# Rotary attention with the scores made twice, four heads in 32-row strips and the batches interleaved

## The chip, the cores and the metric

The kernel runs on one core of one Trainium2 chip. The metric is the device time of one execution in microseconds (us), the median of several executions. TensorE is written PE (its weight loads PEld), VectorE DVE, ScalarE ACT, GpSimd POOL and SyncE SP.

## The reference

The program computes two transformer layers on x of 4 batches x 512 rows x 256 columns, all float32. Only the last attention of the second layer is touched. There it is `x = x + attn(layernorm(x))` with 16 heads of 16 columns:

```
q, k, v = (proj(Wq), proj(Wk), proj(Wv))
cos, sin = _rope_tables(S, dh)
q = _apply_rope(q, cos, sin)
k = _apply_rope(k, cos, sin)
scores = jnp.einsum('bhqd,bhkd->bhqk', q, k) / math.sqrt(dh)
causal = jnp.tril(jnp.ones((S, S), dtype=bool))
scores = jnp.where(causal, scores, jnp.finfo(jnp.float32).min)
probs = jax.nn.softmax(scores, axis=-1).astype(v.dtype)
attn = jnp.einsum('bhqk,bhkd->bhqd', probs, v)
attn = attn.transpose(0, 2, 1, 3).reshape(B, S, D)
return jnp.einsum('bsi,oi->bso', attn, Wo)
```

## The kernel before

Eight stages run one after another, each in a block of its own with a barrier between them: a wide attention, a small feed-forward, a differential attention, the feed-forward again, a "splat" attention, a mixture of experts (moe), the rotary attention (`rope`), and the moe again. x stays in on-chip memory. Only the rope stage is changed; differential and splat keep `build_small_attention`, which builds the rope stage too before the change.

Its rope stage loops over the four batches, and one batch ends before the next begins (only the layernorm of the next is made early). For a batch it goes through two parts.

Preparation: rows are transposed (`x_normed_T`) and projected to q, k and v (L948); DVE rotates q and k (`drain_rotated`, L1227 to L1234); `split` (L1288 to L1296) cuts each float32 value into three bfloat16 parts and lays eight products of parts side by side, so that a bfloat16 product over 128 rows gives the float32 score; `make_stack` (L956) transposes these for each of 16 heads, with 32 copies out of PSUM on ACT and DVE (L1104, L1305).

Cells: a cell is one head and one tile of 128 queries, 64 in a batch, 128, 256, 384 or 512 keys wide. In each, PE makes the scores (L1003) and adds the mask (L1005), DVE takes the row maximum (L1310), ACT makes exp(score - maximum) and its row sum (L1116, two instructions), PE transposes the probabilities (L1014), ACT or DVE copies them out (L1092, L1094), and after each four heads PE multiplies them with v in four 32-column strips (L1025), transposes back (L1035) and DVE divides by the sum. The transposes of a cell come LAG = 4 cells after its scores. A batch ends with the output projection (L1079) and the addition to x. The order on every engine is the written order of the code; engines meet at semaphores only.

## Time and profile before

| | |
|---|---|
| median of three runs | 4137.73 us (4134.15 to 4139.4) |
| the profiled execution | 4142.54 us, its span 4140.9 us |
| mean granted PE clock | 0.912 of full speed |
| PE busy over the span | 83% |
| DVE, ACT, POOL busy | 57%, 40%, 16% |
| rope stage within the span | about 3111 to 3542 us |

Busy is the time in which an engine has an instruction in flight; matmuls are pipelined, so PE busy is no measure of PE at its peak. The granted clock has two levels, 1.0 (2.4 GHz) and 0.5 (1.2 GHz); a number between them is a mean over a stretch. A float32 matmul of the program shows as two MATMUL records and two LDWEIGHTS records, a bfloat16 matmul or a transpose as one of each.

### The profile page before, as it was taken

What the parts mean: (1) busy time and instruction counts of PE and PEld (TensorE: products, weight loads), DVE (VectorE), ACT (ScalarE), POOL (GpSimd) and SP (SyncE); (2) the same over time, 40 slices, a digit from 0 to 9 for tenths busy, and PEclk for the clock granted to TensorE, in tenths of its full rate; (3) what the DMA queues carried; (4) which work ended last, traced back from release to release, by engine and by line L of the source; (5) the groups of instructions that cost most, each with busy time, mean ns of one, the idle gap of its engine ahead of it and who ended that gap; (6) DMA issues with size and microseconds to landing.
All of it is one profiled execution on the core that took longest, in us unless ns stands there. A gap on an engine that the chain in (4) does not pass through costs nothing. (4 is left out here: it accounts for less than half of the span.)

```text
span 4140.9 us, 58182 instructions
## 1 busy us (share of the span) xinstructions
PE 3419.5 (83%) x17932; PEld 2077.1 (50%) x18036; DVE 2365.6 (57%) x5760; ACT 1637.8 (40%) x4696; POOL 666.1 (16%) x1752
## 2 busy tenths in 40 slices
PE   8999999976676776557777778899996777799998
PEld 5656565644443444244545545444444555444444
DVE  4444444554867868468779795333336666533333
ACT  2333333321856758028577583100005666210000
POOL 0000000010635437105143342000000000000000
PEclk9999999986977878569899998999998999999999
DMA  2111111100000000010000001122110000112211
GB/s 67 49 34 46 40 46 40 46 25 11 2 2 2 2 2 1 5 39 2 2 2 1 2 2 49 16 43 43 31 13 12 1 0 0 49 20 42 43 31 31
DMA packets 33275, 92.03 MB, mean 22 GB/s; under 512 B 4708, under 2 KB 9956, under 8 KB 30440
## 3 DMA queue, kind: packets, MB, share of 16 engines
q1 hardware_dynamic: 29928, 80.43, 8.2%
q0 software_dynamic: 3072, 8.39, 0.7%
q8 instruction: 117, 1.92, 0.2%
q14 instruction: 158, 1.29, 0.1%
HBM read 69.93 MB, written 2.10 MB: 17 GB/s over the span
## 5 line engine op out<-in xcount | busy, mean ns | idle before, releaser
L1829 ACT ACTIVATE moe_silu<-bank 128x512 f32<-128x512 f32 x64 | 38.3, 598 | 738.9 <-PE bank L1724 738.9
L1116 ACT ACTIVATE differential_probs<-bank,differential_neg_max 128x128 f32<-128x128 f32 (+3 forms) x512 | 269.6, 540 | 70.6 <-DVE differential_neg_max L1310 68.0
L1005 PE MATMUL bank<-causal,ident_bf 128*128 128x128 bf16 x1280 | 280.3, 229 | 19.0 <-ACT rope_probs L1116 5.6
L696 DVE COPY big_pT<-bank 128x128 f32<-128x128 f32 (+3 forms) x256 | 125.8, 491 | 290.0 <-PE bank L546 288.9
L1116 ACT ACTIVATE splat_probs<-bank,splat_neg_max 128x128 f32<-128x128 f32 (+3 forms) x512 | 270.8, 545 | 42.0 <-DVE splat_neg_max L1310 40.4
L639 ACT ACTIVATE big_probs<-bank,big_neg_max 128x128 f32<-128x128 f32 (+3 forms) x256 | 134.5, 528 | 336.2 <-DVE big_neg_max L683 336.2
L523 PE MATMUL bank<-x_normed_T,big_w 128*128 128x512 f32 x512 | 250.6, 614 | 0.0
L1310 DVE TENSOR_REDUCE differential_neg_max<-bank 128x1 f32<-128x128 f32 (+3 forms) x512 | 226.0, 483 | 37.4 <-PE bank L1005 35.6
L1310 DVE TENSOR_REDUCE splat_neg_max<-bank 128x1 f32<-128x128 f32 (+3 forms) x512 | 225.8, 482 | 35.7 <-PE bank L1005 35.2
L1717 PE MATMUL bank<-moe_xeT,moe_w 128*128 128x512 f32 x512 | 236.8, 605 | 0.0
L1014 PE MATMUL bank<-ident,differential_probs 128*128 128x128 f32 x640 | 144.3, 332 | 95.7 <-DVE differential_probs L1316 95.5
L1982 DVE SCALAR_TENSOR_TENSOR x_resid<-bank,moe_share,x_resid 128x256 f32<-128x256 f32 x256 | 106.2, 477 | 180.2 <-PE bank L1762 180.2
L1424 POOL TENSOR_TENSOR splat_inv<-splat_total,minus_one 128x1 f32<-128x1 f32 x256 | 141.7, 554 | 418.7 <-ACT splat_probs L1116 417.5
L1424 POOL TENSOR_TENSOR differential_inv<-differential_total,minus_one 128x1 f32<-128x1 f32 x256 | 142.6, 557 | 275.9 <-ACT differential_probs L1116 274.8
L1961 DVE TENSOR_TENSOR moe_hT<-bank,moe_silu 128x512 f32<-128x512 f32 x64 | 44.3, 692 | 244.0 <-ACT moe_silu L1829 244.0
L1014 PE MATMUL bank<-ident,splat_probs 128*128 128x128 f32 x640 | 122.9, 291 | 67.8 <-DVE splat_probs L1316 67.8
L535 PE MATMUL bank<-big_kT,big_qT 128*128 128x128 f32 (+3 forms) x512 | 176.9, 441 | 0.0
L554 PE MATMUL bank<-big_pT,big_v 128*128 128x512 f32 (+3 forms) x512 | 156.6, 450 | 20.9 <-DVE big_pT L696 20.9
L750 POOL DMA_DIRECT2D big_wo<-in_big_wo x64 | 35.0, 547 | 790.4 <-PE bank L563 790.1
L1717 PEld LDWEIGHTS bank<-moe_xeT,moe_w 128*128 128x128 f32 x512 | 92.0, 189 | 139.6 <-issue 139.6
L1003 PE MATMUL bank<-differential_k_stack,differential_q_stack 128*128 128x128 bf16 (+3 forms) x476 | 135.0, 333 | 27.7 <-ACT differential_probs L1116 22.9
L1761 PE MATMUL bank<-moe_w,moe_hT 128*128 128x256 f32 x512 | 153.6, 381 | 2.7 <-DVE moe_tailT L1973 2.7
(354 smaller groups left out, 8039.9 us busy)
## 6 DMA issues: line engine op xcount, KB each, us to landing
big_w<-in_big_w SPq DMA_DIRECT2D x64, 449.0 KB, 3.2
moe_w<-in_moe_w SPq DMA_DIRECT2D x16, 1248.0 KB, 5.7
moe_rep<-moe_softT SPq DMA_DIRECT2D x128, 128.0 KB
big_wo<-in_big_wo POOLq DMA_DIRECT2D x64, 128.0 KB, 2.3
moe_sw<-in_moe_shared SPq DMA_DIRECT2D x2, 1088.0 KB, 5.8
x_resid<-in_x SPq DMA_DIRECT2D x1, 2048.0 KB, 8.4
out<-x_resid SPq DMA_DIRECT2D x1, 2048.0 KB, 7.5
splat_pT<-in_splat_pos SPq DMA_DIRECT2D x1, 1024.0 KB, 7.4
```

The lines of the kernel that those rows point to most:

```text
L523: last = nc.tensor.matmul(c.bank[:, (QV, K)[part], :], cols(k), c.xnT[:, k, :], start=(k == 0), stop=(k == KD - 1))
L535: nc.tensor.matmul(c.bank[:, bank, 0:width], qT[:, slot, i * P:width], kT[:, slot, 0:width], start=True, stop=False)
L554: mm = nc.tensor.matmul(c.bank[:, OTB, j * P:T], v[:, slot, j, :], pT[:, slot, j, j * P:T], start=(j == 0), stop=(j == NT - 1))
L639: nc.scalar.activation(probs[:, i, 0:width], c.bank[:, S0 + i % 2, 0:width], ACT.Exp, bias=neg_max[:, slot, i:i + 1], accum_out=total[:, s ...
L1003: nc.tensor.matmul(c.bank[:, bank, 0:width], stack[q][:, h, i * P:width], stack[k][:, h, 0:width], start=(first == 0), stop=False)
L1005: nc.tensor.matmul(c.bank[:, bank, i * P:width], c.ident_bf[:, :], c.causal[:, :], start=False, stop=True).then_inc(s_filled[m].sem, 1)
L1014: last = nc.tensor.transpose(c.bank[:, T_BANKS[n % len(T_BANKS)], j * P:(j + 1) * P], probs[0][:, n % (LAG + 1), j * P:(j + 1) * P], c.ide ...
L1116: nc.scalar.activation(probs[m][:, n % (LAG + 1), 0:width], c.bank[:, 2 * m + n % DEEP, 0:width], ACT.Exp, bias=neg_max[m][:, n:n + 1], ac ...
L1310: nc.vector.tensor_reduce(neg_max[m][:, n:n + 1], c.bank[:, 2 * m + n % DEEP, 0:(n % NT + 1) * P], axis=AX.X, op=ALU.max, negate=True).the ...
L1424: nc.gpsimd.tensor_tensor(inv[:, n:n + 1], total[1][:, n:n + 1], c.minus_one[:, :], ALU.pow)\
L1717: nc.tensor.matmul(c.bank[:, bank, :], cols(e, "w1", start=k * W1 + (i + 1) * P, n=P), xeT[:, u % 2, k, :], start=(k == 0), stop=False)
L1761: nc.tensor.matmul(out, hT[:, u % 2, t * P:(t + 1) * P], cols(e, "down"), start=True, stop=False)
```

## The change

`build_strips` builds the rope stage in place of `build_small_attention`. The splitting and the stacks are gone. A group of four heads is transposed at once: head j of the group lies in rows 32j to 32j+31 of `q_strip` and `k_strip`, with 16 rows of data. Work is cut in lanes, twelve for a group (192 in all): lane kind 0, 1 or 2 for each of the four heads. A lane is one PSUM bank of one head's scores: kind 0 is 512 columns, kind 1 is 384 and 128, kind 2 is 256.

For each lane PE makes the scores in float32 from one 32-row strip (`scores`), and DVE adds a mask and takes the row maximum in one instruction, which the listing shows as two (`maxima`, "ISA"); the maximum goes to column 16 of the head in `q_rows`, where k has -1. After all twelve lanes of a group the strip with the maximum in it is transposed once more (`q2 strip`), and 18 slots after its scores (E_LAG) a lane's scores are made again, keys by queries and with the maximum already taken off (`shifted_scores`, 17 rows). `hide_future` adds the mask to them by bfloat16 matmuls of 32 columns, four or eight to a lane. ACT makes the exponentials straight into `pT`, with no row sum, since v has columns of ones that give it. So no probabilities are transposed or copied. All else that PE fills is an entry of `plan` with a slot number; a slot is one lane on each engine, and slots run on over the four batches, so the preparation of a batch lies among the lanes of the one before. POOL sets up the buffers at the start, and SP loads the mask strips in 16 transfers behind the six loads of before. The loop over batches is gone, the code is written out.

```diff
+S_BANKS, E_BANKS, M_BANKS = (0, 1, 2), (3, 4, 5), (6, 7)
+LANES = 12
+QUERY_LANES = (((3, 0),), ((2, 0), (0, 3 * P)), ((1, 0),))
+KEY_LANES = (((0, 0),), ((1, 0), (3, 3 * P)), ((2, 0),))
+LANE_AT = (0, T, 2 * T)
+LANE_WIDTH = (T, T, T // 2)
+KEY_AT = (0, T, 2 * T, T + 3 * P)
+LIVE = 2 * T + T // 2
...
+    span = LANES * maps
+    lanes = units * LANES
+    E_LAG = span + 6
+    V_LAG = LANES + E_LAG + 2
+    ROWS_LAG = V_LAG + 2
+    RMS_LAG = ROWS_LAG + 5
+    OUT_LAG = ROWS_LAG + (8 if kind == "differential" else 2)
...
+    MOMENTS, NORMED, FIRST_T, PROJECT = (-44, -42, -38, -34) if not two else (-60, -57, -52, -48)
+    wide = lambda n: range(n * NT // 512)
...
+    for b in range(B):
+        start = batch_slot(b)
+        plan += [(start + FIRST_T + k, "xT", b, k) for k in range(KD)]
+        at = start + PROJECT
+        for what, n in (("q", QH), ("k", KH), ("v", VH)):
+            for part in wide(n):
+                plan.append((at, what, b, part))
+                at += 2
+        for g in range(NG):
+            first = start + g * span
+            plan.append((first - 9, "q strip", b, g))
+            plan += [(first - 7 + 2 * i, f"k strip {i}", b, g) for i in range(maps)]
+            plan.append((first + span + 4, "q2 strip", b, g))
+        out = (per_batch * (b + 1) - 1) * LANES + OUT_LAG
+        for at in range(per_batch):
+            u = b * per_batch + at
+            plan += [(u * LANES + V_LAG, "values", b, at), (u * LANES + ROWS_LAG, "rows", b, at)]
+        plan += [(out + k, "oT", b, k) for k in range(KD)]
+        plan += [(out + 2 + half, "y", b, half) for half in range(2)]
+    plan.sort(key=lambda f: f[0])
...
+    def owner(what):
+        if what in ("q", "k", "rows", "y") or what == "v" and kind == "differential":
+            return "vector"
+        return "scalar"
...
+        q_rows = sb("q_rows", [P, 2, NT, H1, STRIP])
+        k_rows = sb("k_rows", [P, 2, NT, STEP + H1 * STRIP])
+        v_rows = sb("v_rows", [P, 2, NT, VH // DH1, STRIP])
...
+        def _(sp):
+            for n in loads:
+                sp.dma_start(held[n][:], ins[f"{kind}_{n}"]).then_inc(loaded[n].sem, 16)
+            for j in range(HG):
+                for part in range(NT):
+                    sp.dma_start(future[STRIP * j:STRIP * (j + 1), part, :], c.causal[STRIP * part:STRIP * (part + 1), :])\
+                      .then_inc(future_loaded.sem, 16)
...
+            def fill(what, b, part):
+                n = number[what, b, part]
+                bank = m_bank(n)
+                if n >= 2:
+                    wait_drained(pe, *plan[n - 2][1:])
...
+            def scores(lane):
+                u, lane_kind, j = unit_of(lane)
+                b, g, m = group_of(u)
+                if lane % span == 0:
+                    wait_drained(pe, f"k strip {maps - 1}", b, g)
+                if lane >= len(S_BANKS):
+                    after(pe, max_ready, lane - len(S_BANKS) + 1)
+                rows = slice(STRIP * j, STRIP * j + STEP * m + dk)
+                s = b * NG + g
+                for i, at in QUERY_LANES[lane_kind]:
+                    last = nc.tensor.matmul(c.bank[:, S_BANKS[lane % len(S_BANKS)], at:at + (i + 1) * P],
+                                            q_strip[rows, s % 2, i * P:(i + 1) * P], k_strip[m][rows, s % 3, 0:(i + 1) * P],
+                                            start=True, stop=True)
+                last.then_inc(s_filled.sem, 1)
+            def shifted_scores(lane):
+                u, lane_kind, j = unit_of(lane)
+                b, g, m = group_of(u)
+                if lane % span == 0:
+                    wait_drained(pe, "q2 strip", b, g)
+                if lane >= len(E_BANKS):
+                    after(pe, exp_done, lane - len(E_BANKS) + 1)
+                rows = slice(STRIP * j, STRIP * j + STEP * m + dk + 1)
+                s = b * NG + g
+                for i, at in KEY_LANES[lane_kind]:
+                    nc.tensor.matmul(c.bank[:, E_BANKS[lane % len(E_BANKS)], at:at + T - i * P],
+                                     k_strip[m][rows, s % 3, i * P:(i + 1) * P], q2_strip[rows, s % 2, i * P:T],
+                                     start=(at == 0), stop=False, skip_group_check=True)
+            def hide_future(lane):
+                u, lane_kind, j = unit_of(lane)
+                rows = slice(STRIP * j, STRIP * (j + 1))
+                for i, at in KEY_LANES[lane_kind]:
+                    for part in range(NT):
+                        first = at + part * STRIP
+                        last = nc.tensor.matmul(c.bank[:, E_BANKS[lane % len(E_BANKS)], first:first + STRIP],
+                                                future[rows, part, :], eye[rows, :],
+                                                start=False, stop=True, skip_group_check=True)
+                last.then_inc(e_filled.sem, 1)
+            def values(bank, b, part):
+                u = b * per_batch + part
+                g = part // maps
+                after(pe, exp_done, LANES * (u + 1))
+                for i in range(NT):
+                    for j in range(HG):
+                        last = nc.tensor.matmul(bank[STRIP * j:STRIP * (j + 1), i * P:T],
+                                                v_rows[:, b % 2, i, (g * HG + j) // kv_repeat, :],
+                                                pT[:, u % 2, j, KEY_AT[i]:KEY_AT[i] + T - i * P],
+                                                start=(i == 0), stop=(i == NT - 1))
+                return last
...
+            after(pe, zeroed, 4)
+            after(pe, eye_ready, 1)
+            after(pe, future_loaded, future_loaded.per)
+            for slot in range(first_slot, last_slot + 1):
+                if 0 <= slot < lanes:
+                    scores(slot)
+                if 0 <= slot - E_LAG < lanes:
+                    shifted_scores(slot - E_LAG)
+                if 0 <= slot - E_LAG - 1 < lanes:
+                    hide_future(slot - E_LAG - 1)
+                for f in due(slot):
+                    fill(*f)
...
+            def exponentials(lane):
+                u, lane_kind, j = unit_of(lane)
+                after(act, e_filled, lane + 1)
+                if u >= 2 and lane % LANES == 0:
+                    after(act, m_filled, number[("values", *divmod(u - 2, per_batch))] + 1)
+                width = LANE_WIDTH[lane_kind]
+                nc.scalar.activation(pT[:, u % 2, j, LANE_AT[lane_kind]:LANE_AT[lane_kind] + width],
+                                     c.bank[:, E_BANKS[lane % len(E_BANKS)], 0:width], ACT.Exp).then_inc(exp_done.sem, 1)
...
+            def maxima(lane):
+                u, lane_kind, j = unit_of(lane)
+                b, g, m = group_of(u)
+                after(dve, s_filled, lane + 1)
+                bank = c.bank[:, S_BANKS[lane % len(S_BANKS)], :]
+                for i, at in QUERY_LANES[lane_kind]:
+                    width = (i + 1) * P
+                    column = STEP * m + dk
+                    last = nc.vector.tensor_tensor_reduce(added[:, lane % len(S_BANKS), at:at + width], bank[:, at:at + width], mask[:, T - width:T],
+                                                          1.0, -3e38, ALU.add, ALU.max,
+                                                          q_rows[:, b % 2, i, g * HG + j, column:column + 1])
+                last.then_inc(max_ready.sem, 1)
+            def finish(bank, b, part, n):
+                g, m = divmod(part, maps)
+                rows = bank.rearrange("p (t h d) -> p t h d", t=NT, d=STRIP)
+                link(nc.vector.reciprocal(row_inv[:, :, :], rows[:, :, :, DH1]))
...
+            for slot in range(first_slot, last_slot + 1):
+                if 0 <= slot < lanes:
+                    maxima(slot)
+                for b in range(B):
+                    if slot == batch_slot(b) + MOMENTS:
+                        norm.moments(dve, b)
+                    if slot == batch_slot(b) + NORMED:
+                        if b:
+                            after(dve, m_filled, number["xT", b - 1, KD - 1] + 1)
+                        norm.rows(dve, b)
...
+        def _(pool):
+            nc.gpsimd.memset(mask[:, :], 0.0).then_inc(mask_filled.sem, 1)
+            nc.gpsimd.memset(q_rows[:, :, :, :, :], 0.0).then_inc(zeroed.sem, 1)
+            nc.gpsimd.memset(k_rows[:, :, :, :], 0.0).then_inc(zeroed.sem, 1)
+            nc.gpsimd.memset(v_rows[:, :, :, :, DH1:STRIP], 1.0).then_inc(zeroed.sem, 1)
...
                 build_moe(c, ins)
+            elif stage in ('rope',):
+                build_strips(c, stage, ins)
             else:
```

Two places in the order of instructions. On PE before, this is the turn from one group of four heads to the next (`rope_k_stack`, `rope_q_stack` are the bfloat16 operands):

```order
L1025 MATMUL bank<-rope_pT,rope_v_rows 32x512 x3
L994 REGISTER_ALU
L1003 MATMUL bank<-rope_k_stack,rope_q_stack 128x384 [waits small_exp0_done]
L1005 MATMUL bank<-causal,ident_bf 128x128
L1014 MATMUL bank<-ident,rope_probs 128x128 [waits small_copied_scalar,small_exp0_done]
L1014 MATMUL bank<-ident,rope_probs 128x128 x2
L1025 MATMUL bank<-rope_pT,rope_v_rows 32x384 x4
L994 REGISTER_ALU
L1003 MATMUL bank<-rope_k_stack,rope_q_stack 128x512 [waits small_exp0_done]
L1005 MATMUL bank<-causal,ident_bf 128x128
```

and this is PE after the change, at the same turn (L1702 `scores`, L1718 `shifted_scores`, L1729 `hide_future`, L1741 `values`):

```order
L1702 MATMUL bank<-rope_k_strip,rope_q_strip 128x384 [waits strip_max_ready]
L1702 MATMUL bank<-rope_k_strip,rope_q_strip 128x128
L1718 MATMUL bank<-rope_q_strip,rope_k_strip 128x512 [waits strip_exp_done]
L1729 MATMUL bank<-rope_eye,rope_future 128x32 x4
L1702 MATMUL bank<-rope_k_strip,rope_q_strip 128x256 [waits strip_max_ready]
L1718 MATMUL bank<-rope_q_strip,rope_k_strip 128x512 [waits strip_exp_done]
L1729 MATMUL bank<-rope_eye,rope_future 128x32 x4
L1741 MATMUL bank<-rope_pT,rope_v_rows 32x512 [waits strip_exp_done,strip_m_drained_scalar]
L1741 MATMUL bank<-rope_pT,rope_v_rows 32x512 x3
L1741 MATMUL bank<-rope_pT,rope_v_rows 32x384 x4
L1741 MATMUL bank<-rope_pT,rope_v_rows 32x256 x4
L1741 MATMUL bank<-rope_pT,rope_v_rows 32x128 x4
```

In every slot PE now has one lane's scores, another's shifted scores and a third's mask, in three different strips of rows, and v is multiplied in one piece. On DVE before, the lanes of maxima alternate with copies of probabilities (L1094):

```order
L1310 TENSOR_REDUCE rope_neg_max<-bank 128x1 [waits small_s0_filled]
L1094 COPY rope_pT<-bank 128x128 [waits small_t_filled]
L1310 TENSOR_REDUCE rope_neg_max<-bank 128x1 [waits small_s0_filled]
L1094 COPY rope_pT<-bank 128x2x128 [waits small_t_filled]
L1310 TENSOR_REDUCE rope_neg_max<-bank 128x1 [waits small_s0_filled]
```

and after the change DVE has this at the end of a group (L1887 the maxima; L1896 and L1902 divide a finished group):

```order
L1887 ISA rope_added,rope_q_rows<-bank,rope_mask 128x384 [waits strip_s_filled]
L1887 ISA rope_q_rows 128x1
L1887 ISA rope_added,rope_q_rows<-bank,rope_mask 128x128
L1887 ISA rope_q_rows 128x1
L1887 ISA rope_added,rope_q_rows<-bank,rope_mask 128x256 [waits strip_s_filled]
L1896 RECIPROCAL rope_row_inv<-bank 128x16 [waits strip_m_filled]
L1902 TENSOR_TENSOR rope_attn<-bank,rope_row_inv 128x4x64 [waits small_chain]
```

The copies are gone, and each maximum has a second instruction that writes one column.

## Rows read from the trace of the kernel before

**Rows 1.** Windows: first batch's two parts, the stage; busy PE, PEld, DVE, ACT, POOL, clock.

```profile
3125.00:3158.00 33.00, 24.11 (x176) 19.46 (x174) 27.95 (x72) 13.57 (x26) 0.00 (x0) 0.83 0.01 1
3158.00:3222.00 64.00, 51.41 (x424) 30.41 (x432) 42.41 (x116) 50.67 (x164) 1.01 (x1) 0.97 0.01 1
3111.00:3545.00 434.00, 322.55 (x2528) 216.05 (x2560) 297.24 (x799) 270.80 (x780) 5.75 (x7) 0.93 0.01 4
```

**Rows 2.** Timeline, start and end of the stage: start us, us, engine, instructions.

```profile
3111.15 0.33 SPq L930 DMA_DIRECT2D rope_wq<-in_rope_wq  x1
3111.53 0.43 SPq L930 DMA_DIRECT2D rope_wk<-in_rope_wk  x1
3121.85 1.57 PEld L224 LDWEIGHTS bank<-ident,x_normed 128*128 128x128 f32 x8 [13.08 <-DVE x_normed L210]
...
3542.08 0.33 SPq L1589 DMA_DIRECT2D moe_gate<-in_moe_gate  x1
```

**Rows 3.** Timeline, preparation of a batch, DVE and PE.

```profile
3128.32 0.29 DVE L1227 TENSOR_TENSOR rope_turned<-bank,rope_cos 128x128 f32<-128x128 f32 x1 [6.52 <-PE bank L948]
3130.82 0.29 DVE L1227 TENSOR_TENSOR rope_turned<-bank,rope_cos 128x128 f32<-128x128 f32 x1
3130.11 3.43 PEld L948 LDWEIGHTS bank<-rope_wk,x_normed_T 128*128 128x128 f32 x16
3158.05 0.23 PE L1003 MATMUL bank<-rope_k_stack,rope_q_stack 128*128 128x128 bf16 x1 [0.80 <-DVE rope_k_stack L1305]
```

**Rows 4.** Timeline, ScalarE at the start of the cells.

```profile
3158.97 0.19 ACT L1116 ACTIVATION_READ_ACCUMULATOR rope_probs<-bank,rope_neg_max 128x1 f32 x1
3159.06 0.47 ACT L1116 ACTIVATE rope_probs<-bank,rope_neg_max 128x256 f32<-128x256 f32 x1
3223.68 1.07 ACT L1152 COPY x_normed_T<-bank 128x512 f32<-128x512 f32 x2 [2.21 <-PE bank L1070]
```

**Rows 5.** Timeline of a moe stage, PE: full-array matmuls and two 64-row strips.

```profile
3704.57 0.19 PEld L1707 LDWEIGHTS bank<-moe_xeT,moe_w 128*128 128x128 f32 x1 [0.24 <-issue]
3705.00 0.19 PEld L1707 LDWEIGHTS bank<-moe_xeT,moe_w 128*128 128x128 f32 x1 [0.24 <-issue]
3700.85 1.13 PE L1724 MATMUL bank<-moe_awT,moe_w 64*128 64x512 f32 x4
3701.91 1.97 PE L1732 MATMUL bank<-moe_xeT,moe_w 128*112 128x512 f32 x4
```

**Rows 6.** Timeline, PE, probabilities times v in four 32-column strips.

```profile
3189.82 1.07 PE L1025 MATMUL bank<-rope_pT,rope_v_rows 128*32 128x512 f32 x8 [0.61 <-ACT rope_pT L1092]
```

**Rows 7.** Timeline, PE, bfloat16 weight loads and float32 transposes.

```profile
3150.22 0.23 PEld L956 LDWEIGHTS bank<-ident_bf,rope_pT 128*128 128x128 bf16 x4 [0.26 <-ACT rope_q_stack L1104]
3228.36 1.04 PE L224 MATMUL bank<-ident,x_normed 128*128 128x128 f32 x8
```

**Rows 8.** VectorE: a timeline row, then groups by shape (busy us, mean ns).

```profile
3262.21 1.68 DVE L1310 TENSOR_REDUCE rope_neg_max<-bank 128x1 f32<-128x128 f32 x4 [0.38 <-PE bank L1005]
L1310 DVE TENSOR_REDUCE rope_neg_max<-bank 128x1 f32<-128x256 f32 x64 | 26.5, 414 | 0.0
L1982 DVE SCALAR_TENSOR_TENSOR x_resid<-bank,moe_share,x_resid 128x256 f32<-128x256 f32 x256 | 106.2, 477 | 180.2 <-PE bank L1762 180.2
```

**Rows 9.** GpSimd groups at the start of the program: busy us, mean ns.

```profile
L164 POOL MEMSET ident<- 128x128 f32 x1 | 0.2, 205 | 0.3 <-POOLq L2170 0.3
```

**Rows 10.** Windows with PE at either clock: two in differential, two in rope.

```profile
1132.00:1142.50 10.50, 6.95 (x68) 3.94 (x65) 8.09 (x23) 7.05 (x27) 7.01 (x19) 1.00 0.01 2
1142.60:1163.00 20.40, 15.27 (x77) 8.68 (x79) 10.58 (x23) 12.00 (x39) 9.48 (x24) 0.50 0.00 0
3176.90:3180.30 3.40, 0.78 (x7) 0.61 (x7) 2.28 (x12) 1.40 (x5) 1.01 (x1) 1.00 0.00 0
3180.30:3183.70 3.40, 3.40 (x19) 2.65 (x18) 3.36 (x10) 1.37 (x4) 0.00 (x0) 0.50 0.01 2
```

**Rows 11.** Timeline, the end of the last batch.

```profile
3530.90 2.36 PE L1025 MATMUL bank<-rope_pT,rope_v_rows 128*32 128x512 f32 x32 [0.75 <-ACT rope_pT L1092]
```

312 lines of the change are left out of this document (309 added, 3 removed).

## The prediction

> **What bounds the kernel now.** I read the windows by stage first: the rope stage takes about 431 us, from its first load at 3111.15 to the first load of the next stage at 3542.08 [rows 2]. Nothing outside it changes, so the prediction is that stage's new length. Over the stage no engine is full: of 434 us PE is busy 323, DVE 297, ACT 271 [rows 1]. The windows of one batch say why: it is two parts with different limits. Preparation takes 33 us with DVE busy 28 of them, while PE waits for rotated and split parts; the cells take 64 us with ACT busy 51 and PE 51 [rows 1]. A batch (108 us, a quarter of 431) is their sum and some 10 us for the output, because nothing of the next batch's preparation lies in the cells of this one. After the change all of it is interleaved, so the question is no longer which part waits for what, but which engine has most work in total.
>
> **ScalarE** loses the row sums and the copies of probabilities. Two copies of 512 columns take 1.07 us, 0.48 from one to the next [rows 4]. An exponential of 512 columns without a row sum should go at that pace, and one of 256 at about 0.27: 4 x (0.48 + 0.48 + 0.27) = 4.9 us for a group of four heads. With 22 copies a batch at 0.5 it is 7.7 us a group, 16 groups: 123 us. ACT is out of the question as a bound.
>
> **VectorE.** Per head before, four maxima over 1280 columns run in 1.68 us back to back [rows 8]. The new instruction has two tensor inputs and an accumulator; the trace has none like it. The nearest row is the scalar-tensor-tensor, 477 ns for 256 columns against 414 for the plain maximum [rows 8], so I add 0.06 to each of four: 1.92 us. The second instruction I price by ScalarE's accumulator read, which moves the next instruction back by 0.09 us (3158.97 to 3159.06) [rows 4]: 0.36. Together 2.3 us a head, 146 us for 64 heads. Bounds: 1.68 (nothing added) and 3.4 (both inputs read one after the other, 108 and 218 us). Rotation stays, 2.5 us a part by the two starts 3128.32 and 3130.82 [rows 3], 16 parts: 40 us. Norms, divisions and additions to x stay; they are some 16 operations of 256 columns a batch, at the 0.41 of a maximum of that width [rows 8], and a dozen small ones: 7.5 us, 30 for four. The splits, the stacks and the copies of probabilities go. DVE: about 216 us, bounds 178 and 288.
>
> **TensorE, lanes.** A full-array float32 matmul of 512 columns is two passes, 0.43 us each by the starts 3704.57 and 3705.00 [rows 5], 0.85 together. The float32 scores of a head are 1280 columns, twice over now: 4.3 us, where bfloat16 needed a quarter for one. If strips ran one after another, this alone would be 273 us. But the trace shows strips side by side. Two matmuls in 64-row strips, four passes, take 1.06 us to the next line (3700.85 to 3701.91) where four full passes take 1.71 [rows 5]; four 32-column strips, eight passes, take 1.07 us from the first start to the last end, where 3.4 would be serial [rows 6]. Neither is a 32-row strip, but both strips of rows and strips of 32 are there. I take it that a matmul waits only for the strip that it uses, and that matmuls start in the order written. Then a slot's scores and shifted scores start together; the mask of a lane must wait for the shifted scores of the slot ahead, and the next scores use that mask's strip. Two slots take one matmul and one mask. The mask is four or eight bfloat16 weight loads of 128 columns at 0.057 each (four in 0.23) [rows 7]: 0.23, or 0.45 in kind 1. So a slot is (0.85 + 0.23)/2 = 0.54 us for kind 0, (0.85 + 0.45)/2 = 0.65 for kind 1, (0.43 + 0.23)/2 = 0.33 for kind 2, and a group 4 x 1.52 = 6.1 us.
>
> The Trainium skill, "TensorE: Matmul & The Clock Gate", Part 3, says that matmuls are strictly first in, first out in start and end. By that rule a group's lanes are the 6.1 us above; with strips that overtake each other they would be 5.2. Rows here do not decide it.
>
> **TensorE, the rest.** Per batch: q, k and v are 48 passes at 3.43/16 = 0.214 us [rows 3], 10.3 us; the output projection 16 passes, 3.4; four times values at 2.36 (32 passes at a group's end) [rows 11], 9.4; 80 transposes at 0.107 (eight in 1.04, of which 0.3 is the end of the last) [rows 7], 8.6. Sum 31.7 us. Each of the 30 fills of a batch goes from 32-row strips to the full array and back: at 3700.85 the strips' 1.06 us is 0.2 above their two passes of 0.43 [rows 5], and I take 0.3 us for both ways, 9 us. A group's share is 40.7/4 = 10.2 us, and 1 us for fills that wait until both streams are through. With the lanes: 17.3 us, 277 us for 16 groups. This is more than DVE's 216, so **PE becomes the bound**.
>
> **Start and end.** POOL now clears about 11,000 columns before anything starts; 128 take 205 ns [rows 9], most of it fixed, so at a nanosecond a column it is some 9 us (bounds 3 and 17). SP issues 22 loads at 0.43 [rows 2], the last at +9.5, landed at +12. Before, the first transposes start 10.7 us in (3121.85) [rows 2]; I take 15 now. Then transposes, copies and the first projection, 5 us; four rotations, 10 us; strips, 3 us and waits, 2: the first scores at +35. Shifted scores start 18 slots later, at DVE's pace of 0.7, so at +48, when some 13 of PE's 277 us are done. At the end values, a copy, transposes, the output and the addition follow the last exponential: 11 us, as from 3530.90 to 3542.08 before [rows 11]. Near each of three batch changes four rotations fall into eight slots: DVE needs 8 x 0.77 + 10 = 16 us, PE 13; 3 us each, 9. Sum: 48 + (277 - 13) + 11 + 9 = 332 us at full clock.
>
> **The clock.** In rope now it is 0.93 in the mean [rows 1]: at 3180.3 it fell to 0.5, and PE had been busy 0.78 of the 3.4 us before; in the low stretch it was busy throughout, and the level came back [rows 10]. In the first 13 us of lanes PE has little to do and will fall; with three strips going it should come back. I add 5% of PE's 264 us, 13 us. **Stage: 345 us instead of 431, 86 us less.** The profiled execution took 4142.54 us, 5 above the median of 4137.73: 4056 for that one, and for the median 4052. I say **4050 us**.
>
> **Rivals.**
> - **PE is cheaper, DVE the bound (17%).** If strips overtake each other (5.2 a group) and a change of strip size costs nothing, PE is 16 x (5.2 + 8) = 211 us, DVE's 216 decides: 35 + 216 + 15 = 266, plus bad joints, some 275: 156 less, 3980 us. For it: four column strips' eight passes in 1.07 us, which leaves 0.2 above two passes for everything else [rows 6]. Against: every fill waits for drains.
> - **The clock stays low for half the stage (13%).** In differential PE was busy 75% over 20 us at half clock and stayed there, with 66% busy at full clock just before [rows 10]: a kernel whose PE mostly works can sit at the low level. Here a strip of 32 rows may be too thin to keep the clock up. Half of PE's 264 us at half clock adds 132: 332 + 132 = 464, 33 more, 4170 us. It decides against the change from about 100 us of PE work at the low clock. The same page, Part 1, says that the default is throttled and activity releases it; what counts as activity in a strip no row here shows.
> - **32-row strips of float32 run one after another, or the clock is low throughout (15%).** This is the other side, with one mechanism: the lanes cost a group 4 x (4.3 + 0.9) = 20.8 instead of 6.1 us. 16 x 14.7 = 235 us more: 567, 136 us slower, 4274. It decides from a lane price of 6.1 + 86/16 = 11.5 us, little over half the serial one. Against it are rows 5 and 6; for it, that no row has 32-row strips or mixes float32 and bfloat16 strips. Low clock throughout gives 332 + 264 = 596, about 4300.
> - **The mask, the fills or the maxima at their upper bounds** leave the main case: DVE at 288 us gives 35 + 288 + 24 = 347.
>
> **How the numbers follow.** Main case 55%, with 4000 to 4105 as its own range (PE's lanes 5.2 to 7, fills 8.5 to 12, start 40 to 55). DVE-bound 17%, half-low clock 13%, serial or low throughout 15%. The range takes in the first three and leaves the last: 3965 to 4200. A measurement here can tell 0.2%, about 8 us. Faster: main, DVE-bound and a third of the half-low case, 0.75; within 0.2%: 0.03; slower: 0.22.
>
> **What would show it.** In the new trace: two LDWEIGHTS or MATMUL starts of L1702 and L1718 within some ten ns of each other, and the mask's right behind; a group of twelve slots in about 17 us; DVE idle, waiting for PE, and PE's idle time before L1702 small. DVE's maximum of 512 columns at about 0.75 us and its second row at about 0.1. The clock at 0.9 or more from the first shifted scores on. ACT under half busy. The first L1702 some 35 us and the first L1718 some 48 us into the stage. I am wrong if strips start 0.4 us apart, if the windows show 0.5 for long, or if PE mostly waits for `max_ready`: then the chain of scores, maximum and bank is the bound and not the sum of work.

## The result, and the profile after

The changed kernel takes **4158.21 us** (median, 4150.34 to 4159.44) beside 4137.49 us for the kernel before in the same comparison: a ratio of 1.0047, 95% interval 1.0033 to 1.0062. It is slower by 0.5%, some 20 us. The prediction was 4050 us and faster. The profiled execution has a span of 4150.5 us.

First the stage's start and end in the timeline (start us, us, engine, line, instruction, idle before and its releaser), as in [rows 2]:

```profile
3101.51 0.33 SPq L1618 DMA_DIRECT2D rope_wq<-in_rope_wq  x1
3101.98 3.51 POOL L1952 MEMSET rope_q_rows<- 128x4096 f32 x1
3111.24 1.41 DVE L198 BATCH_NORM_STATS2 stats<-x_resid 128x6 f32<-128x256 f32 x4 [9.31 <-POOL rope_k_rows L1960]
3115.93 1.94 PE L1639 MATMUL bank<-ident,x_normed 128*128 128x128 f32 x8 [16.40 <-DVE x_normed L210]
3136.67 1.13 PE L1702 MATMUL bank<-rope_k_strip,rope_q_strip 16*128 16x512 f32 x6 [0.68 <-ACT rope_k_strip L1780]
3169.46 0.69 PE L1718 MATMUL bank<-rope_q_strip,rope_k_strip 17*128 17x512 f32 x1
3555.12 0.33 SPq L2099 DMA_DIRECT2D moe_gate<-in_moe_gate  x1
```

The stage is 3101.51 to 3555.12, 453.6 us instead of 430.9 [rows 2]: 22.7 more, which agrees with the 20.7 between the medians. (The two profiled spans, 4150.5 and 4140.9, are only 9.6 apart: in the changed kernel's the unchanged stages ahead happened to take 9.6 less, to 3101.51 instead of 3111.15, and those behind 3.4 less.) The predicted 345 us was missed by 109.

The windows of the stage, which answer to the third row of [rows 1]: window, length, busy us (instructions) of PE, PEld, DVE, ACT and POOL, granted clock, DMA share, GB/s:

```profile
3170.00:3360.00 190.00, 189.18 (x1512) 117.60 (x1509) 89.59 (x382) 72.01 (x138) 2.01 (x2) 0.75 0.00 1
3360.00:3556.00 196.00, 188.35 (x1471) 112.43 (x1467) 63.82 (x261) 67.45 (x132) 0.12 (x1) 0.70 0.00 1
3104.00:3556.00 452.00, 425.66 (x3136) 260.40 (x3136) 184.43 (x772) 146.84 (x281) 11.37 (x11) 0.71 0.01 3
```

The reader sees two things at once. PE is busy to 189 of 190 us, so it is the bound, as forecast; DVE and ACT are at half or less. And the clock is 0.71, where the stage before had 0.93 [rows 1]. It has two levels, 2.4 and 1.2 GHz, so 452 x (1 - 0.71) = 131 us are lost, against the kernel at the high level. What is left, 452 x 0.71 = 321 us, is called work at full clock below. It is a length times a clock printed in two digits, so it is good to some 2 to 4 us, and PE's idle time is in it; here PE is busy 94% of the stage, so it is close to PE's work.

Three windows inside, in which PE hardly stops, and the timeline row of the values ahead of the third:

```profile
3262.80:3303.70 40.90, 40.08 (x392) 26.72 (x391) 23.15 (x95) 16.74 (x32) 0.00 (x0) 1.00 0.01 1
3399.40:3419.80 20.40, 20.40 (x133) 11.38 (x133) 5.48 (x26) 5.90 (x13) 0.00 (x0) 0.50 0.00 1
3419.80:3423.20 3.40, 3.40 (x49) 2.64 (x46) 2.26 (x9) 2.02 (x5) 0.00 (x0) 1.00 0.02 5
...
3415.08 4.50 PE L1741 MATMUL bank<-rope_pT,rope_v_rows 128*32 128x512 f32 x32
```

The first is the output projection and values of one batch and the projections of another beside the lanes, much full-array work, and it is at full clock. The second is a group of four heads that is nearly all lanes: half clock for 20 us with PE 100% busy. The clock comes back at 3419.8, right behind the 128-row values of L1741 (3415.08 to 3419.58), and falls again at 3423.2, after one fill of four transposes (3420.76) and some three slots of lanes. The next two groups (low from 3423.2 and from 3447.1, 20.5 us each) repeat it. Idle time does not explain it, as it could in the last two rows of [rows 10], where the fall came after PE had been busy only 0.78 of 3.4 us.

The groups of the stage by shape (busy us, mean ns | idle before them and its releaser):

```profile
L1718 PE MATMUL bank<-rope_q_strip,rope_k_strip 17*128 17x512 f32 x128 | 79.9, 913 | 0.0
L1702 PE MATMUL bank<-rope_k_strip,rope_q_strip 16*128 16x512 f32 x128 | 73.8, 782 | 1.5 <-DVE rope_q_rows L1887 0.8 <-ACT rope_k_strip L1780 0.7
L1887 DVE CUSTOM_DVE_ANT_0 rope_added<-bank,rope_mask 128x512 f32<-128x512 f32 x64 | 43.4, 690 | 45.5 <-PE bank L1702 45.5
L1887 DVE DVE_READ_ACCUMULATOR2_ANT rope_q_rows<- 128x1 f32 x256 | 21.2, 83 | 0.0
L1793 ACT ACTIVATE rope_pT<-bank 128x512 f32<-128x512 f32 x128 | 71.4, 595 | 75.7 <-PE bank L1729 43.5 <-remote 32.2
```

DVE and ACT wait for PE's banks; PE hardly waits for them. Last, the slots in PE's timeline, first at full and then at half clock:

```profile
3300.47 0.67 PE L1702 MATMUL bank<-rope_k_strip,rope_q_strip 16*128 16x512 f32 x1
3300.98 0.59 PE L1702 MATMUL bank<-rope_k_strip,rope_q_strip 16*128 16x512 f32 x1
3301.17 0.58 PE L1718 MATMUL bank<-rope_q_strip,rope_k_strip 17*128 17x384 f32 x1
3301.19 0.36 PE L1729 MATMUL bank<-rope_eye,rope_future 32*128 32x32 bf16 x8
3301.40 0.67 PE L1702 MATMUL bank<-rope_k_strip,rope_q_strip 16*128 16x512 f32 x1
3301.60 0.54 PE L1718 MATMUL bank<-rope_q_strip,rope_k_strip 17*128 17x384 f32 x2
...
3423.59 1.20 PE L1702 MATMUL bank<-rope_k_strip,rope_q_strip 16*128 16x512 f32 x1
3425.47 1.20 PE L1702 MATMUL bank<-rope_k_strip,rope_q_strip 16*128 16x512 f32 x1
```

A slot (from one first pass of scores to the next) is 3301.40 - 3300.47 = 0.93 us at full clock and 1.88 at half: twice as long, so no other engine's time is in it. Two streams of passes run side by side, the scores' and the shifted scores', but within each stream one pass follows another, though they are in different strips. Passes that start 0.4 to 0.5 us apart and windows at a clock of 0.5 for long are two of the signs of being wrong that the prediction named.

### The profile page after: what moved, and what is told of

Its sections match the earlier page's. It is cut to its first block and busy times, and to the rows that moved or that the text cites. A ratio compares the mean times of both kernels' runs of the same rounds, so it can differ in the third digit from the quotient of the medians.

```text
span 4150.5 us, 57581 instructions
## 1 busy us (share of the span) xinstructions
PE 3518.6 (85%) x18612; PEld 2113.5 (51%) x18612; DVE 2252.7 (54%) x5745; ACT 1513.7 (36%) x4197; POOL 673.5 (16%) x1758
## 5 line engine op out<-in xcount | busy, mean ns | idle before, releaser
L1005 PE MATMUL bank<-causal,ident_bf 128*128 128x128 bf16 x1024 | 222.7, 230 | 0.0
L1887 DVE CUSTOM_DVE_ANT_0 rope_added<-bank,rope_mask 128x512 f32<-128x512 f32 (+3 forms) x256 | 116.8, 488 | 183.7 <-PE bank L1702 182.9
L1702 PE MATMUL bank<-rope_k_strip,rope_q_strip 16*128 16x384 f32 (+3 forms) x512 | 193.3, 609 | 2.6 <-DVE rope_q_rows L1887 2.0
L1718 PE MATMUL bank<-rope_q_strip,rope_k_strip 17*128 17x384 f32 (+3 forms) x512 | 179.8, 592 | 1.7 <-ACT rope_pT L1793 1.6
L1003 PE MATMUL bank<-differential_k_stack,differential_q_stack 128*128 128x128 bf16 (+3 forms) x512 | 144.4, 335 | 30.7 <-ACT differential_probs L1116 25.5
```

Of the source, the lines that this page charges most:

```text
L1003: nc.tensor.matmul(c.bank[:, bank, 0:width], stack[q][:, h, i * P:width], stack[k][:, h, 0:width], start=(first == 0), stop=False)
L1005: nc.tensor.matmul(c.bank[:, bank, i * P:width], c.ident_bf[:, :], c.causal[:, :], start=False, stop=True).then_inc(s_filled[m].sem, 1)
L1702: last = nc.tensor.matmul(c.bank[:, S_BANKS[lane % len(S_BANKS)], at:at + (i + 1) * P], q_strip[rows, s % 2, i * P:(i + 1) * P], k_strip[m ...
L1718: nc.tensor.matmul(c.bank[:, E_BANKS[lane % len(E_BANKS)], at:at + T - i * P], k_strip[m][rows, s % 3, i * P:(i + 1) * P], q2_strip[rows, ...
```

## The experiments

Theory A, after this reading: lanes in 32-row strips do not hold the clock up, and full-array work does. Its rival B: the clock falls for another reason that goes with long busy stretches, whatever the rows. Differences to the kernel before are taken within each comparison. The runs rows128, one_strip, no_mask, rows32, rows64 and shifted128 compute something else than the reference; the exponential is scaled by 0.001 in them, a line that the diffs below leave out.

**warm512**: a full-array matmul in each slot.

```diff
+                warm = future[:, :, :].rearrange("p t c -> p (t c)")
+                for _ in range(1):
+                    nc.tensor.matmul(c.bank[:, E_BANKS[lane % len(E_BANKS)], 0:512], future[:, 0, :], warm[:, 0:512],
+                                     start=True, stop=True, skip_group_check=True)
                 rows = slice(STRIP * j, STRIP * j + STEP * m + dk + 1)
```

> The changed kernel with one more matmul in each of the 192 slots, ahead of the shifted scores: bfloat16, all 128 rows and columns, 512 columns of the mask's table, into the bank that the shifted scores then overwrite (the result is the same). Theory A (work in 32-row strips does not hold the granted clock up, full-array work does): the stage's clock rises from 0.71 to over 0.9. PE's work of the stage at full clock is 0.71 x 452 = 321 us; 192 more matmuls at 0.21 for their columns and up to 0.2 for changing the strip size add 40 to 80: a stage of 360 to 400 instead of 454, about 4065 to 4105 us. Theory B (the clock falls whatever PE's rows are, for example because PE is busy for long): it stays near 0.7, the 40 to 80 us become 57 to 112, 4215 to 4270 us.

Measured: 4495.92 us, ratio 1.0883 (1.0865 to 1.0901). Neither theory had this. The window 3170 to 3770:

```profile
3170.00:3770.00 600.00, 600.00 (x2636) 289.71 (x2635) 141.39 (x578) 121.22 (x223) 2.01 (x2) 0.61 0.00 1
```

Two misses. A matmul on all rows in each slot costs more than its columns: the stage's 781 us at a clock of 0.61 are 476 us at full clock, 155 more than 321, or 0.8 a slot, where I had 0.4. That is about what losing the overlap of the strips costs (148 in one_strip, below). And the clock did not rise but fell to 0.61, though full-array matmuls had been added to each slot. The fair run to set beside it is one_strip, which has no overlap and no added matmul and sits at 0.59: against that the added work did not lower the clock, and hardly raised it. So A in its coarse form ("add some full-array work") is wrong, and the run by itself doesn't speak against B.

**rows128**: scores and shifted scores over all rows.

```diff
-                rows = slice(STRIP * j, STRIP * j + STEP * m + dk)
+                rows = slice(0, P)
...
-                rows = slice(STRIP * j, STRIP * j + STEP * m + dk + 1)
+                rows = slice(0, P)
```

> The changed kernel with scores and shifted scores over all 128 rows instead of a strip of 16 or 17 (so the four heads of a group are summed, and the exponential is scaled by 0.001 to stay finite; instruction counts are the same). Nothing runs side by side now. At full clock the passes of a group are 2 x 4 x 2 x 1280 columns at 0.00083 us, 17 us, against 8.5 to 9 now, 130 to 150 us more for 16 groups. Theory A: the clock is over 0.9 throughout, the stage 321 + 140 = 461 divided by 0.95, some 485 us, 4190 us; it could even be as long as now. Theory B: clock near 0.7, stage 650 us, 4355.

Measured: 4215.43 us, 1.0202 (1.0182 to 1.0223), 84 us above the kernel before.

```profile
3170.00:3600.00 430.00, 429.95 (x2862) 263.82 (x2862) 146.87 (x603) 140.38 (x259) 2.01 (x2) 1.00 0.00 1
```

The clock is 1.00 over 430 us, with PE as busy as ever. B is refuted: same engine, same instruction count, same or more work, and the high level throughout. With all rows in use no two passes lie side by side (513 us at 0.98, 502 at full clock), 180 us more work than in the changed kernel; the clock gives back 120 of them, for the stage is 59 us longer.

**one_strip**: the same loss of overlap, with the rows left thin.

```diff
-                rows = slice(STRIP * j, STRIP * j + STEP * m + dk)
+                rows = slice(0, dk)
...
-                rows = slice(STRIP * j, STRIP * j + STEP * m + dk + 1)
+                rows = slice(0, dk + 1)
...
-                rows = slice(STRIP * j, STRIP * (j + 1))
+                rows = slice(0, STRIP)
```

> The changed kernel with all lanes and masks in strip 0 (every head of a group becomes its first one; exponential scaled by 0.001): nothing can run side by side, and the rows stay 16, 17 and 32. If strips overlap by half now, as the starts in the trace say, PE's work goes from 321 to 461 us at full clock. Theory A: clock as low as now or lower, 0.6 to 0.7: stage 660 to 770 us, 4365 to 4475. Theory B: the clock follows busy time, not rows; as full busy, 0.7: 650, 4355. If strips gave nothing anyway, no change: 4158.

Measured: 4491.3 us, 1.087 (1.0848 to 1.0892); the stage takes 795 us at a clock of 0.59.

```profile
3170.00:3770.00 600.00, 600.00 (x2435) 348.12 (x2434) 141.18 (x577) 120.15 (x219) 2.01 (x2) 0.58 0.00 1
```

At full clock that is 469 us (expected 461), so the strips' overlap is worth 148 us of PE's work. Beside rows128 it is the cleanest pair: both serial, both 100% busy, 16 and 17 rows at 0.58 and 128 at 1.00. Why 128 rows cost 33 us more of work than one strip is open.

**no_mask**: 12 instead of 64 mask matmuls a group.

```diff
-                    for part in range(NT):
+                    for part in range(1 if at == 0 else 0):
```

> The changed kernel with 12 instead of 64 mask matmuls a group (most of the future is not masked; exponential scaled by 0.001). 52 x 16 = 832 of them less. By the starts in the changed kernel's trace one costs 0.025 us at full clock, 21 us, at the clock of 0.71 29 us less: about 4129. By the 0.057 of the prediction 47 us, 66 at that clock: 4092. Both theories of the clock allow either; if the clock rises when strips' share falls, A gives a few us more.

Measured: 4137.19 us, 1.002 (1.001 to 1.003), 6 us above the kernel before instead of 21. The stage is 440 us at 0.73: 321 at full clock, as with all masks. The masks cost PE nothing that can be seen there; in the timeline above they lie under the shifted scores of another strip. By the products, the 13 us of the stage are the clock's, 0.71 to 0.73; why it is higher without masks was not tested.

**rows32** and **rows64**: more rows at the same or half the number of strips.

```diff
-                rows = slice(STRIP * j, STRIP * j + STEP * m + dk)
+                rows = slice(STRIP * j, STRIP * (j + 1))
```

(and the same in the shifted scores; for rows64, both are `slice(2 * STRIP * (j // 2), 2 * STRIP * (j // 2 + 1))`).

> The changed kernel with all 32 rows of each strip in scores and shifted scores instead of 16 and 17 (the rows added hold zeros, and in the scores an old maximum times -1, so the output differs; exponential scaled by 0.001). Same strips, same side by side. With all 128 rows the granted clock was 1.00 over the whole of the lanes, with 16 and 17 it is 0.71. If what counts is the number of rows that a matmul works with, 32 rows raise the clock a little, to 0.75 to 0.85: stage 380 to 430 us, 4085 to 4135. If what counts is the strip (its size, or how many strips lie idle), nothing changes: 0.71, 4158.

> The changed kernel with scores and shifted scores in 64-row strips, two heads summed in each (output differs; exponential scaled by 0.001). A slot's scores and shifted scores are in different halves, so the overlap of two stays; PE's work at full clock stays near 321 us. If 64 rows hold the clock (as in the kernel before, whose 64-row bfloat16 strips had 0.93): stage 325 to 350 us, 4030 to 4055. If only the full array holds it: 0.75, 430 us, 4130. If 64-row strips do not overlap at all: at clock 1.0 about 500 us as with 128 rows, 4210.

Measured: rows32 4060.44 us, 0.9822 (0.9802 to 0.9841), 72 us below the kernel before; rows64 4141.66, 1.0023 (1.0012 to 1.0033). I had expected a part of the clock from 32 rows and most of the time from 64, and it came out the other way round. With 32 rows the stage is 361 us: the same strips, the same overlap, 333 us of work at full clock against 321, and the clock at 0.92, 1.00 for 273 us on end. With 64 the clock is high too (0.94 over the stage), but work is 414 us. (The expectation's remark on 64-row bfloat16 strips in the kernel before is wrong: its bfloat16 scores use 128 rows, [rows 3].)

```profile
3170.00:3525.00 355.00, 355.00 (x2862) 210.34 (x2860) 147.53 (x608) 140.29 (x258) 2.01 (x2) 0.98 0.00 1
```

Work lies between that of the strips and the serial 502: 81 us more than with four strips of 32 rows. That two halves leave the mask and the next scores no free strip would explain it; it was not tested.

**shifted128**: the shifted scores alone over 128 rows.

```diff
-                rows = slice(STRIP * j, STRIP * j + STEP * m + dk + 1)
+                rows = slice(0, P)
```

> The changed kernel with the shifted scores alone over all 128 rows (heads summed; exponential scaled by 0.001), the scores left in their strips. Nothing overlaps: PE's work at full clock is that of all 128 rows, 501 us, or that of one strip for all, 466. Half of the lanes' columns are now in full rows. If the clock follows the share of full-row work, it lies between 0.59 (one strip) and 0.98 (128 rows), at 0.75 to 0.85: stage 560 to 670 us, 4270 to 4375. If half the time in full rows is enough to hold it: 510, 4215.

Measured: 4379.05 us, 1.0593 (1.0566 to 1.0619).

```profile
3170.00:3770.00 600.00, 599.95 (x2873) 304.25 (x2872) 155.55 (x641) 141.16 (x259) 2.02 (x2) 0.77 0.00 1
```

The clock lies between the serial kernels' 0.58 and 1.00, as expected if it follows the mix. The work, 685 x 0.77 = 527 us, is even above that of rows128 and of the expectation (466 to 501), and the time 4 us above its range; why is open.

**rows32_clean**: 32 rows with the reference's result.

```diff
+                    if what == "q" and b >= 2:
+                        link(nc.vector.memset(q_at(b, tiles, dk, 1), 0.0))
                     last = rotate(what, part, bank, q_at(b, tiles, 0, DH1) if what == "q" else k_at(b, tiles))
```

(and the rows of rows32).

> The changed kernel with all 32 rows of a strip in scores and shifted scores, with the reference's result: the rows added are zeros in the queries or the keys, and VectorE sets the maximum's column back to zero ahead of the rotation of batches 2 and 3 (4 small memsets of 128x64, 0.1 to 0.2 us each). Nothing else differs. If the clock follows the number of rows, whatever they hold, it is as with 32 rows before: stage 360 us, 4060 us, 1.8% below the kernel before. If it was the stale maxima's activity that held the clock there, the clock falls to 0.7 again and it takes 4158.

Measured: 4060.94 us, **0.9821** (0.9807 to 0.9834). 74 us below the kernel before, some 93 to 97 below the change as it was made (by the ratios or by the medians), from rows that hold zeros in the queries, the keys or both. rows32, whose row 16 also held old maxima, took the same time, so it was not they that held the clock. The windows to compare with those of the changed kernel, and two rows of its timeline that are one group apart:

```profile
3104.00:3170.00 66.00, 45.10 (x168) 29.06 (x169) 33.35 (x142) 8.80 (x14) 11.71 (x9) 0.72 0.07 20
3170.00:3360.00 190.00, 188.03 (x1925) 124.64 (x1923) 111.37 (x473) 89.67 (x174) 2.01 (x2) 1.00 0.01 2
3104.00:3468.00 364.00, 333.54 (x3136) 215.76 (x3136) 185.60 (x780) 146.46 (x281) 13.85 (x12) 0.92 0.02 5
```

```profile
3167.66 0.69 PE L1718 MATMUL bank<-rope_q_strip,rope_k_strip 32*128 32x512 f32 x1
...
3351.23 0.67 PE L1702 MATMUL bank<-rope_k_strip,rope_q_strip 32*128 32x512 f32 x1
...
3366.36 0.67 PE L1702 MATMUL bank<-rope_k_strip,rope_q_strip 32*128 32x512 f32 x1
```

In the same 190 us the trace has 1925 records of PE instead of 1512. Their number in the stage is the same (x3136), and so is the busy time of DVE and ACT. Work at full clock is 333 us (362 x 0.92), some 12 above the change's; what differs is the clock.

**shifted32** and **scores32**: each stream alone.

> The changed kernel with all 32 rows in the shifted scores alone (one line; the rows added are zeros on both sides, the result is the same); the scores keep 16 rows. The work at full clock stays 321 to 333 us. If the clock follows the mean of what the two streams use, it lies halfway between 0.71 and 0.92, 0.80 to 0.83: stage 400 us, 4105. If one stream at 32 rows is enough: 360, 4060. If both are needed: 450, 4155.

> The same with all 32 rows in the scores alone (and the maximum's column cleared for batches 2 and 3); the shifted scores keep 17. By symmetry as shifted32: 4105 if the mean counts, 4060 if one stream is enough, 4155 if both are needed. A difference between the two of more than 10 us would say that the streams do not count alike.

Measured: 4112.05 us, 0.9949 (0.9933 to 0.9966), and 4093.27 us, 0.9906 (0.9889 to 0.9922), with

```profile
3170.00:3500.00 330.00, 326.65 (x2892) 202.39 (x2886) 148.63 (x624) 135.00 (x261) 2.02 (x2) 0.81 0.01 1
3170.00:3476.00 306.00, 302.59 (x2849) 191.07 (x2847) 143.41 (x604) 132.65 (x256) 2.02 (x2) 0.86 0.01 1
```

Against the change, the shifted scores alone bring some 42 us and the scores alone some 61, both some 95; against the kernel before they are 21, 40 and 74 us faster. shifted32 has one line changed and nothing to clear, and would by itself have made the change faster than the kernel before, by 0.5%. That the scores count for more than the shifted scores stays unexplained.

**lag5** and **mask_first**: is the slot of 0.94 us a matter of order?

```diff
-    E_LAG = span + 6
+    E_LAG = span + 5
```

```diff
+                if 0 <= slot - E_LAG - 1 < lanes:
+                    hide_future(slot - E_LAG - 1)
                 if 0 <= slot - E_LAG < lanes:
                     shifted_scores(slot - E_LAG)
-                if 0 <= slot - E_LAG - 1 < lanes:
-                    hide_future(slot - E_LAG - 1)
```

> The kernel of 32 rows with shifted scores 17 slots behind the scores instead of 18. In a slot the scores of strip j are then beside the shifted scores of strip j+3, with the mask in j+2 and the next scores in j+1, a strip in which nothing is under way. Theory C (the slot of 0.94 us comes from the next scores and the mask using one strip, behind shifted scores that start late): a slot falls to 0.6 to 0.8, 128 slots by 0.15 to 0.3: 20 to 40 us off, 4020 to 4040. Theory D (two streams of passes, each in order, are all that PE has; the slot is the two passes of a matmul and a start): no change, 4060. The shifted scores now follow the scores in their strip by one slot; if that collides, up to 0.4 a slot more, 4110.

> The kernel of 32 rows with the mask of the lane ahead written before the shifted scores in each slot instead of behind them. Theory C (the next scores wait for a mask that stands behind late shifted scores): the mask is done 0.2 to 0.4 us earlier, 20 to 40 us off. Theory D: the mask still waits for the last pass of its lane, and now holds up the shifted scores: no change to 0.2 a slot more, 4060 to 4100.

Measured, beside 4060.94 for their base: lag5 4079.02 us (0.9864, 0.9849 to 0.9879), mask_first 4096.61 (0.9904, 0.9889 to 0.992). Both are slower, by 18 and 36 us. Three first passes of scores in lag5's timeline:

```profile
3292.78 0.69 PE L1702 MATMUL bank<-rope_k_strip,rope_q_strip 32*128 32x512 f32 x1
3293.72 0.69 PE L1702 MATMUL bank<-rope_k_strip,rope_q_strip 32*128 32x512 f32 x1
3294.66 0.69 PE L1702 MATMUL bank<-rope_k_strip,rope_q_strip 32*128 32x512 f32 x1
```

The slot is still 0.94 us with a free strip for the next scores, so Theory C, that the slot comes from the next scores and the mask sharing a strip, is out. The unchanged slot is what Theory D says (each stream in order, a slot being the two passes of one matmul and a start); the 18 us more are not in these slots and were not followed up. The order as changed is the best of the three.

**bf16_strips**, **bf16_rows32**, **bf16_values**: what if the lanes have one pass.

```diff
-        q_strip = sb("q_strip", [P, 2, T])
+        q_strip = sb("q_strip", [P, 2, T], BF16)
```

(so too q2_strip and k_strip; bf16_rows32 adds rows32_clean, bf16_values on top of that pT and v_rows in BF16). q, k and the maxima are rounded to bfloat16 once in all three, the probabilities and v in the last.

> The changed kernel with the strips of q, q2 and k in bfloat16 (their values are rounded once; everything else stays): one pass at a quarter of the time instead of two. Lanes have 512 columns in 0.21 us or less instead of 0.85: of 321 us at full clock some 110 to 130 go, PE's work becomes about 200 and DVE, 184 us busy and not scaled by the clock, is near the bound. If strips' share of the time decides the clock, it rises to 0.8 or more: stage 260 to 300 us, 3965 to 4005. If the clock falls to half just as often: 200/0.65 = 310 to 340, 4015 to 4045. If the lanes are bound by instruction issue or by masks, over 340.

> The kernel of the run ahead with bfloat16 strips of q, q2 and k as well. With bfloat16 strips and 16 rows the stage was 312 us at a clock of 0.79, 247 at full clock, and DVE and ACT were busy 0.65 and 0.5 of it. If 32 rows hold the clock as well in one pass as in two, 0.95 or more over the lanes: stage 255 to 275 us, 3955 to 3975. If PE's gaps (busy 0.88) bring the clock down: no gain, 4013. If DVE or the bank waits take over, 280 to 290: 3985.

> The kernel with bfloat16 strips and 32 rows, with probabilities and v in bfloat16 as well, so that the values take one pass at a quarter of the time. Values were 4 x 16 x 2.36 us at most, of which three quarters, up to 28 us per 16 groups at full clock, go. If PE still bounds the stage (296 us, 256 at full clock, DVE busy 184): 20 to 30 us off, 3975 to 3985. If DVE's maxima and the waits for banks bound it now: under 10 us off, 3995 to 4003. If PE's longer gaps bring the clock down as far: no change.

Measured: 4013.03 us (0.9708, 0.9691 to 0.9725), 4003.67 (0.9684, 0.967 to 0.9698) and 3992.9 (0.9658, 0.9642 to 0.9674). The last two at work:

```profile
3170.00:3383.00 213.00, 185.59 (x2337) 113.32 (x2335) 135.90 (x594) 124.10 (x254) 2.02 (x2) 0.90 0.01 2
3170.00:3381.00 211.00, 186.89 (x2061) 117.82 (x2059) 134.76 (x590) 124.69 (x249) 2.02 (x2) 0.72 0.01 2
```

bf16_strips came out at 313 us at 0.79, above the 260 to 300 that I had for a clock of 0.8: work at full clock is 248 us and not about 200. In these kernels PE stands idle for some 55 of some 300 us, and that is in the 248; busy time times clock is 258 x 0.79 = 204. bf16_rows32 is above its first range too: 297 us instead of 255 to 275, at 0.87. Row count helps less with one pass: 32 rows took the clock from 0.79 to 0.87 over the stage, where with two passes they took it from 0.71 to 0.92. bf16_values shows the limit. (Its expectation should read 16 x 2.36 us for the values, of which 28 is three quarters.) Its work at full clock is some 41 us less (258 and 217), its clock 0.73 over the stage instead of 0.87, and its stage in the profiled execution no shorter, 298 and 297 us. PE's busy time did not fall (238 and 242 us over the stage): in the windows above the values went from 42.2 to 15.4 us busy, but a pass of the shifted scores (all widths together), whose code is the same, went from a mean of 318 to 381 ns. The medians are 11 us apart, and the two intervals touch; the profiled execution of bf16_rows32 was the fastest of five and that of bf16_values the slowest of four, so their equal stages make the gain look smaller than it is. The clocks speak for the third case of the expectation; that the stage would be shorter at a steady clock was not tested. These are the fastest versions that were run: 3.2% to 3.4% below the kernel before, by the ratios 3.6% to 3.9% below the change.

## Why the prediction was wrong

**The step that failed is "The clock".** It read: "In the first 13 us of lanes PE has little to do and will fall; with three strips going it should come back. I add 5% of PE's 264 us, 13 us." Measured are 131 us. The step took [rows 10] as saying that a busy PE gets its clock back. Those rows are of matmuls over all 128 rows; lanes of 16 and 17 rows stayed at 1.2 GHz for 20 us with PE busy to 100%. rows32_clean, which changes nothing but the rows (and four small clears), brings 0.71 to 0.92 over the stage, and rows128 beside one_strip brings 0.58 to 1.00 with no overlap in either: the number of rows that matmuls work with decides here, and rows of zeros count. Whether it is the rows of the weight loads or of the matmuls, which change together, no run separates.

**The rival that came true** is "The clock stays low for half the stage (13%)", by its own sum: 332 + 132 = 464 us and 4170, measured 453.6 us and 4158. Some 262 of 452 us were at 1.2 GHz, in which 131 us of work at full clock were done. It named the point from which it decides, 100 us; it was passed. The range, 3965 to 4200, reached to this rival and so holds the time, but 4050 and "faster" were wrong. The words "a strip of 32 rows may be too thin" were nearly the cause; the strip was wide enough, and half of it was not used. Its chance was too low, and that is the error of judgement: no row of the trace before had a thin strip, so nothing spoke for the main case's 5% either.

Here the Trainium skill, "TensorE: Matmul & The Clock Gate", Part 1, has activity release the clock, and describes it by how busy the engine has been. This case's trace does not agree for thin matmuls: PE 20.40 of 20.40 us busy at 0.50, and 429.95 of 430 at 1.00 with 128 rows.

**With the clock held up, the rest of the sum nearly holds, in part by luck.** The prediction had 332 us for the stage at full clock and 345 with a loss of 13. rows32_clean takes 362, of which 333 are work at full clock; 15 of the 17 us more lie before the first shifted scores, at +63 instead of +48. From the first shifted scores to the stage's end it is 3167.66 to 3466.39, 299 us, against (277 - 13) + 11 + 9 + 13 = 297. But that agreement is two errors that cancel:

- **The slot** was 0.93 us, not 0.54 or 0.65. "I take it that a matmul waits only for the strip that it uses" was wrong within a stream: the second pass of scores starts 0.51 after the first, the next lane's first pass 0.42 after that, in another strip; and the first L1718 stands 0.19 us behind L1702's second pass, not some ten ns behind its first. "Two slots take one matmul and one mask" should have been one slot, one matmul (two passes), with the mask nearly hidden. In rows32_clean a group takes 3366.36 - 3351.23 = 15.1 us; the prediction's 17.3 counted a quarter of the batch's projections and output in it, and without those (by its own prices 10.3 + 3.4 us, 16 transposes at 0.107 and 10 fills at 0.3, together 18.4 us a batch) it is 12.7. (A batch has 32 fills and not 30: two of each of x_normed_T, q, k, v, the transposed output and y, and five in each of four groups; that is 2.4 us more over four batches and of no weight.)
- **The batch's own part** was too dear. From the first shifted scores to the end of the last exponential rows32_clean has 3167.66 to 3453.22, 286 us. 16 groups at 15.1 are 242 of them; some 44 are left for what I priced at 4 x 18.4 + 9 = 83, or 64 if only the three preparations and outputs that lie in this stretch are counted. This split is worked out from one group, and why the batch's part is so cheap was not tested.

**The mask** was priced at 0.23 to 0.45 a lane; no_mask shows under 0.1 (321 us of work with and without, over 192 lanes).

**VectorE** was right: "146 us for 64 heads" is 123.9 (the four widths, 64 each, at 0.69, 0.56, 0.42 and 0.29) + 21.2 = 145 busy. The stage's DVE is 184 against 216; rotation and norms cost less than I took. DVE was not the bound, as said. **ScalarE**: 147 against 123, under half, of no weight.

**Start and end.** The clear took 9.7 us until DVE's first instruction (predicted 9), the first transposes start at +14.4 (15), the first scores at +35.2 (+35). The first shifted scores came at +68 and not +48; at +63 with 32 rows. "Shifted scores start 18 slots later, at DVE's pace of 0.7" was wrong: in these slots PE has the group's fills and the scores' passes, and it was at half clock for 27 of these 33 us. At the end 11 us were predicted; the last exponential ended some 13 us before 3555.12.

**The other rivals.** That strips run one after another is wrong: one_strip costs 148 us more work. DVE is the bound in none of the kernels: even in bf16_values it is busy 135 of 211 us.

## What to carry to other kernels

When a change makes matmuls thinner (fewer rows of the array each), read the granted clock in the changed kernel's windows before anything else: a busy PE at 0.5 is a sign of it. Rows of zeros that fill the strip cost some 12 us of work here and brought the kernel from 4158 to 4061 us. Full-array matmuls between strips were no repair here (warm512, 4496 us). And a cut in PE's work may be taken back by the clock: look at work at full clock (window x clock) and at time apart, as in bf16_values.

## What the runs showed of the hardware that was not expected

- The granted clock depends on how many rows the matmuls use, and not only on PE being busy; rows of zeros count. From 3170 on, lanes at 16 and 17 rows have 0.75 and 0.70, one stream at 32 rows 0.81 or 0.86, both at 32 1.00 (3170 to 3360), 64 rows 0.98, 128 rows 1.00. All are of float32 matmuls of two passes with the same other work among them; where much of that lies among the lanes, 16 and 17 rows had 1.00 too (3262.8 to 3303.7). With one pass, in bfloat16, 16 and 32 rows had 0.79 and 0.87 over the stage.
- Four strips gave two streams, not four: passes of one kind follow one another 0.42 to 0.51 us apart though each lane has its own strip, and the streams overlap. A second pass of L1718 starts at 3301.60, after the first pass of L1702 that is behind it in the program (3301.40). The Trainium skill, "TensorE: Matmul & The Clock Gate", Part 3, says that matmuls start strictly in program order; for a second pass of a float32 matmul the trace doesn't agree.
- Eight bfloat16 mask matmuls of 32 columns take 0.36 us from first start to last end, and they vanish behind another strip's work.
- One bfloat16 full-array matmul of 512 columns in each slot among the strips cost 0.8 us of PE's work at full clock (155 us over 192 slots).
- The fused maximum's second instruction, the read of its result, is 83 ns busy, about the 0.09 us of ScalarE's that was taken for it.
